# First feed-forward block of a two-layer transformer: every token through both experts under a mask, or tokens sorted by expert and one expert per pass

**Profiler page.** The page is one execution under the profiler, slowest core; times in us unless marked ns, Lnnn a source line. Parts: engine busy times, 40 slices in busy tenths (PEclk is TensorE's granted clock), DMA queues, the critical chain, the costliest instruction groups (busy, mean ns, idle before and its releaser), DMA issues. The chain is left out here.

```text
span 2207.6 us, 28630 instructions
## 1 busy us (share of the span) xinstructions
PE 1945.2 (88%) x10080; PEld 1340.2 (61%) x10080; DVE 1182.3 (54%) x3562; ACT 864.1 (39%) x1604; POOL 653.8 (30%) x710
## 2 busy tenths in 40 slices
PE   4899999999999769999996477999999999999987
PEld 3555555555655547777775344666666666666666
DVE  4555555554552244444442454657675766666664
ACT  1445554444455344444443132333333333333422
POOL 1122332323224100000000254444445454544432
PEclk7679999999999879999998666999999999999998
DMA  6432432523310030000012355142424141413222
GB/s 142 69 59 47 79 57 52 85 46 64 54 35 30 19 116 29 29 29 29 29 47 78 76 138 155 38 125 49 125 52 127 44 137 44 127 44 106 68 86 91
DMA packets 99598, 157.66 MB, mean 71 GB/s; under 512 B 10880, under 2 KB 57728, under 8 KB 99456
## 3 DMA queue, kind: packets, MB, share of 16 engines
q1 hardware_dynamic: 99456, 155.83, 29.3%
HBM read 90.78 MB, written 23.07 MB: 52 GB/s over the span
## 5 line engine op out<-in xcount | busy, mean ns | idle before, releaser
L622 DVE CUSTOM_DVE_ANT_0 l_ps<-l_ps,l_causal 128x128 f32<-128x128 f32 (+3 forms) x512 | 239.7, 515 | 140.6 <-PE l_ps L835 138.4
L732 ACT ACTIVATE l_probs<-l_ps 128x384 f32<-128x384 f32 (+1 forms) x384 | 195.3, 525 | 133.1 <-PE l_ps L848 109.6
L1951 DVE CUSTOM_DVE_ANT_0 l_ps<-l_ps,l_band 128x192 f32<-128x192 f32 (+1 forms) x512 | 163.4, 364 | 149.0 <-PE l_ps L2383 145.2
L63 PE MATMUL l_ps<-l_fxt,l_gu_ring 128*128 128x512 f32 x768 | 216.5, 419 | 0.0
L1897 POOL TENSOR_TENSOR l_h_hl<-l_hidden,l_h_hl 128x512 fp32r<-128x512 f32 x96 | 131.8, 1373 | 284.9 <-ACT l_h_hl L2289 284.9
L63 PE MATMUL f_ps<-f_xm,f_w 128*128 128x512 f32 x768 | 202.1, 400 | 5.3 <-DVE f_xm L1173 5.3
L1286 PE MATMUL f_ps<-f_h_hl,f_w 128*128 128x512 f32 x768 | 198.1, 396 | 8.3 <-DVE f_h_hl L1190 6.5
L1190 DVE TENSOR_TENSOR f_h_hl<-f_h_f,f_h_hl 128x512 fp32r<-128x512 f32 x128 | 87.5, 691 | 199.5 <-ACT f_h_hl L1230 199.5
L835 PE MATMUL l_ps<-l_k_st,l_q_st 48*128 48x128 f32 (+3 forms) x512 | 168.9, 413 | 20.9 <-issue 11.0
L848 PE MATMUL l_ps<-l_q_st,l_k_st 50*128 50x128 f32 (+3 forms) x512 | 170.5, 396 | 9.9 <-DVE l_rowmax L622 5.1
L2383 PE MATMUL l_ps<-l_k_st,l_q_st 48*128 48x192 f32 (+1 forms) x512 | 136.5, 329 | 47.8 <-issue 18.3
(11 more groups left out here) (226 smaller groups left out, 3568.0 us busy)
## 6 DMA issues: line engine op xcount, KB each, us to landing
l_gu_ring<-gu_scratch SPq DMA_DIRECT2D x64, 512.0 KB, 3.3
l_down_ring<-down_scratch SPq DMA_DIRECT2D x64, 256.0 KB, 3.2
l_q_st<-l_qk SPq DMA_DIRECT2D x96, 128.0 KB, 4.5
l_k_st<-l_qk SPq DMA_DIRECT2D x96, 128.0 KB, 6.4
l_q_st<-l_rot_hl SPq DMA_DIRECT2D x96, 128.0 KB, 4.5
l_x<-x SPq DMA_DIRECT2D x16, 512.0 KB, 4.0
l_x<-in_x_dram SPq DMA_DIRECT2D x8, 512.0 KB, 3.8
l_x_res<-in_x_dram SPq DMA_DIRECT2D x8, 512.0 KB, 3.8
```

What stands on the lines that cost most here:

```text
L63: ins = pe.matmul(out, w[:, i, k, wcols], x[:, j, k, xcols], start=(n == 0), stop=(n == 3 * blocks - 1))
L622: ins = dve.tensor_tensor_reduce(out=tile, in0=tile, in1=causal[:, S - wide:S], scale=1.0, scalar=-3.0e38, op0=ALU.add, op1=ALU.max, accum ...
L732: act.activation(probs[part][:, r, 0:wide], ps[:, w[1], 0:wide], ACT.Exp, scale=HD ** -0.5)\
L1951: ins = dve.tensor_tensor_reduce(out=tile, in0=tile, in1=band[:, off:off + wide], scale=1.0, scalar=-3.0e38, op0=ALU.add, op1=ALU.max, acc ...
```

**Starting point.**

| | before |
|---|---|
| median of 3 runs | 2212.9 us (2209.18 to 2217.19) |
| profiled execution, its own time | 2209.31 us |
| its span | 2207.6 us |
| TensorE matmul (PE) busy | 1945.2 us (88%) |
| VectorE (DVE) busy | 1182.3 us (54%) |
| ScalarE (ACT) busy | 864.1 us (39%) |
| GpSimd (POOL) busy | 653.8 us (30%) |
| mean granted TensorE clock | 0.921 of full |

**Computes.**

```python
def _L0_ffn_ref(x, gate_w, w1, b1, w2, b2, sw1, sb1, sw2, sb2):
    # D_MODEL 256, HIDDEN 1024, N_ROUTING 2
    xf = x.reshape(-1, D)
    gate_scores = xf @ gate_w.T
    gate_probs = jax.nn.softmax(gate_scores, axis=-1)
    top1 = jnp.argmax(gate_probs, axis=-1)
    one_hot = jax.nn.one_hot(top1, N_ROUTING, dtype=xf.dtype)
    masked = xf[None, :, :] * one_hot.T[:, :, None]
    h = jax.nn.relu(jnp.einsum('end,edh->enh', masked, w1) + b1[:, None, :])
    expert_out = jnp.einsum('enh,ehd->end', h, w2) + b2[:, None, :]
    routing_output = expert_out.sum(axis=0)
    shared = jax.nn.relu(xf @ sw1 + sb1) @ sw2 + sb2
    return (routing_output + shared).reshape(B, S, D)

x = L0_attn_inputs                       # (8, 512, 256)
x = _layernorm(x + _L0_attn_ref(x, ...))
x = _layernorm(x + _L0_ffn_ref(x, ...))
x = _layernorm(x + _L1_attn_ref(x, ...)) # window attention with rotary embedding
x = _layernorm(x + _L1_ffn_ref(x, ...))  # 16 experts and a shared part
```

**Patch.** In `layer0`, VectorE computes for each block of 512 tokens the sign of the difference of the two gate scores, a small matmul with triangular ones counts the tokens before each, and every token gets a place: tokens of expert 0 from the front, tokens of expert 1 from the back of 4608 places (4096 and 512 of padding, written with zeros between the two groups). GpSimd scatters x1 and the sum to these places with indirect DMAs, four of 128 rows of 1 KB for a block and each of the two tensors (64 in all), where SyncE stored each in one DMA. A plan says which expert each of nine passes of 512 places uses. What the expert that is not chosen adds, relu(b1) @ w2 + b2, is computed once in `layer0` and joins the output bias. The buffer `h_f` of `layer0` is single where it was double.

`experts0` does nine passes of 512 rows with 8 tiles each; each pass loads the 2 MB of weights of its expert, by an index that SyncE reads from the plan, into one raw buffer, and splits it in 8 pieces (ScalarE the high part, GpSimd the low part, VectorE in the first pass) into one of two sets. The gate and the masks are gone from this stage. `layer1` reads its blocks by 32 indirect gathers of 128 rows on GpSimd, and SyncE writes each gathered block back to DRAM in token order for the residual.

```diff
+EXPERTS = 2
+SEQ = B * S
+PLACES = SEQ + S
+PASSES = PLACES // S
+BLOCKS = B * NT
...
+                    if u == 1 and k == 22:
+                        st.fetch_absent()
+                    if u == 2 and k == 16:
+                        st.absent(use())
...
                             if k == 1:
-                                st.store(n - 2)
+                                st.choose(n - 2)
                             if k in (6, 7):
                                 st.transpose_f(n - 2, k - 6, use())
+                            if k == 12:
+                                st.count(n - 2, use())
+                            if k == 16:
+                                st.scatter(n - 2)
...
             n = B - 1
-            st.store(n)
             for k in range(KD):
                 st.transpose_f(n, k, use())
-            for g in GROUP_ORDER:
+            st.choose(n)
+            for i, g in enumerate(GROUP_ORDER):
                 group(n, *g)
                 while made:
                     st.halve(*made.pop())
+                if i == 4:
+                    st.count(n, use())
+                    st.scatter(n)
+                    st.set_plan()
             st.output(n)
             for pair in range(NT // 2):
                 st.total(n, pair, use())
...
+                def load_absent(self):
+                    sp.dma_start(e_b1_sb[:], e_b1).then_inc(e_in, 16)
+                    sp.dma_start(e_b2_sb[:], e_b2).then_inc(e_in, 16)
+
+                def fetch_absent(self):
+                    sp.wait_ge(common_lo, 3)
+                    for e in range(EXPERTS):
+                        view = e_w2[e].rearrange("(i j p) n -> i p j n", p=P, i=2)
+                        for i in range(2):
+                            sp.dma_start(e_w2_raw[e][i], view[i]).then_inc(e_in, 16)
+
+                def absent(self, w):
+                    released(sp, w)
+                    sp.dma_start(e_bias_out, e_bias[:]).then_inc(e_out, 16)
+
+                def count(self, n, w):
+                    self.w_c = w
+
+                def set_plan(self):
+                    released(sp, self.w_c)
+                    sp.dma_start(places_out, places[:]).then_inc(plan_out_sem, 16)
+                    sp.wait_ge(planned, 3)
+                    sp.dma_start(plan_out, plan[:]).then_inc(plan_out_sem, 16)
+                    sp.wait_ge(plan_out_sem, 32)
+                    sp.wait_ge(zeroed, 1)
+                    n0 = sp.value_load(plan_out[0:1, PASSES:PASSES + 1], min_val=0, max_val=SEQ)
+                    for rows_out in (x_sorted, sum_sorted):
+                        sp.dma_start(rows_out[bass.ds(n0, S)].rearrange("(p t) d -> p t d", p=P), x_sb[:])\
+                          .then_inc(padded, 16)
...
             class Pool(Stages):
+                def count(self, n, w):
+                    self.w_c = w
+
+                def scatter(self, n):
+                    released(pool, self.w_c)
+                    for t in range(NT):
+                        at = bass.IndirectOffsetOnAxis(places[:, n * NT + t:n * NT + t + 1], 0)
+                        pool.indirect_dma_start(x_sorted, at, x1[:, n % 2, t], None).then_inc(x1_out, 16)
+
+                w_t = [None] * 2
+
+                def total(self, m, pair, w):
+                    self.w_t[pair] = w
+
+                def store_total(self, m):
+                    for use in self.w_t:
+                        released(pool, use)
+                    for t in range(NT):
+                        at = bass.IndirectOffsetOnAxis(places[:, m * NT + t:m * NT + t + 1], 0)
+                        pool.indirect_dma_start(sum_sorted, at, x1[:, m % 2, t], None).then_inc(sum_stored, 16)
+
+                w_x = None
+
+                def transpose_x(self, n, k, w):
+                    self.w_x = w
+
+                def set_plan(self):
+                    filled(pool, self.w_x)
+                    pool.memset(x_sb[:], 0.0).then_inc(zeroed, 1)
...
             class Vector(Stages):
                 w_z = None
+
+                def fetch_absent(self):
+                    dve.wait_ge(e_in, 32)
+                    dve.tensor_scalar(e_h[:], e_b1_sb[:], 0.0, None, ALU.max).then_inc(e_relu, 1)
+                    dve.tensor_tensor(e_both[:], e_b2_sb[:, 0], e_b2_sb[:, 1], ALU.add).then_inc(e_sum, 1)
+
+                def absent(self, w):
+                    filled(dve, w)
+                    dve.wait_ge(e_sum, 1)
+                    for e in range(EXPERTS):
+                        there = ps[:, w[1], (1 - e) * KD:(2 - e) * KD]
+                        ins = dve.tensor_tensor(e_bias[:, e], there, e_both[:], ALU.add)
+                    ins.then_inc(free[w[1]], 1)
+
+                def choose(self, n):
+
+
+                    if n == 0:
+                        dve.wait_ge(gated, 1)
+                    dve.wait_ge(applied, (n + 1) * NT)
+                    dve.tensor_tensor(z_sb[:], x1[:, n % 2], gate_d[:].unsqueeze(1).broadcast_to([P, NT, D]), ALU.mult)\
+                       .then_inc(gated, 1)
+                    dve.wait_ge(gated, n + 2)
+                    dve.tensor_reduce(logit[:], z_sb[:], AX.X, ALU.add).then_inc(logits, 1)
+                    dve.wait_ge(logits, n * 3 + 1)
+                    now = first[:, BLOCKS + n * NT:BLOCKS + (n + 1) * NT]
+                    dve.tensor_scalar(now, logit[:], 0.0, None, ALU.is_ge).then_inc(logits, 1)
+                    dve.wait_ge(logits, n * 3 + 2)
+                    whole = first[:, n * NT:n * NT + 1]
+                    sliding = bass.AP(whole.tensor, whole.offset, [whole.ap[0], [1, NT + 1], [1, BLOCKS]])
+                    dve.tensor_reduce(earlier[:], sliding, AX.X, ALU.add).then_inc(logits, 1)
+
+                def count(self, n, w):
+                    blocks = slice(n * NT, (n + 1) * NT)
+                    now = first[:, BLOCKS + n * NT:BLOCKS + (n + 1) * NT]
+                    dve.scalar_tensor_tensor(away[:], now, 1.0, place_sb[:, blocks], ALU.subtract, ALU.mult)\
+                       .then_inc(counted, 1)
+                    filled(dve, w)
+                    dve.wait_ge(counted, n + 1)
+                    if n == B - 1:
+                        dve.tensor_copy(held[:], ps[0:1, w[1], NT:NT + 1]).then_inc(planned, 1)
+                        dve.tensor_copy(plan[:, PASSES:PASSES + 1], ps[0:1, w[1], NT:NT + 1]).then_inc(planned, 1)
+                    dve.tensor_tensor(places[:, blocks], ps[:, w[1], 0:NT], away[:], ALU.subtract)\
+                       .then_inc(free[w[1]], 1)
+
+                def set_plan(self):
+                    dve.wait_ge(planned, 2)
+                    dve.tensor_scalar(plan[:, 0:PASSES], steps[:], held[:], None, ALU.is_ge).then_inc(planned, 1)
...
-                    after(act, h_lo, tile - 1)
-                    act.activation(h_f[:, r], ps[:, w[1]], ACT.Relu, bias=b1_sb[:, j:j + 1]).then_inc(free[w[1]], 1)
+                    after(act, h_lo, tile)
...
+                def absent(self, w):
+                    pe.wait_ge(e_in, 6 * 16)
+                    pe.wait_ge(e_relu, 1)
+                    bank = take(w)
+                    for e in range(EXPERTS):
+                        for k in range(KD):
+                            for j in range(COMMON):
+                                half = e_w2_raw[e][j // 4]
+                                ins = pe.matmul(bank[:, e * KD + k:e * KD + k + 1], half[:, j % 4, k * P:(k + 1) * P],
+                                                e_h[:, e, j:j + 1], start=(j == 0), stop=(j == COMMON - 1))
+                    ins.then_inc(full, 1)
+
+                def count(self, n, w):
+                    bank = take(w)
+                    pe.wait_ge(logits, n * 3 + 3)
+                    pe.matmul(bank[:, 0:NT + 1], before[:, 1], earlier[:], start=True, stop=False)
+                    pe.matmul(bank[:, 0:NT], before[:, 0], first[:, BLOCKS + n * NT:BLOCKS + (n + 1) * NT],
+                              start=False, stop=True).then_inc(full, 1)
...
         def program(eng, st):
-            st.load_x(0)
-            st.transpose_x(0, True)
-            st.gate(0, True)
-            st.split(0)
-            st.mask(0, 0)
-            st.tile(0, 0)
-            st.split(1)
-            st.mask(0, 1)
-            st.tile(0, 1)
-            for n in range(LAST):
-                st.load_res(n)
-                for j in range(2, TILES0):
-                    st.tile(n, j)
-                    st.down(n, j - 2)
-                    if n == 0 and j in (2, 4):
-                        st.split(j // 2 + 1)
-                    if j == 3:
-                        st.load_x(n + 1)
-                    if j == 7:
-                        st.transpose_x(n + 1, False)
-                    if j == 9:
-                        st.gate(n + 1, False)
-                    if j == 11:
-                        st.mask(n + 1, 0)
-                st.down(n, TILES0 - 2)
-                st.down(n, TILES0 - 1)
```

(280 more changed lines are left out.)

418 lines of the change are left out of this document (171 added, 247 removed).

**Outcome.** New time over old: 0.9429, so faster.

The changed kernel takes 2086.49 us (median of 4 runs, 2084.54 to 2087.78) against 2215.05 us for the kernel before in the same comparison: a ratio of 0.9429, 95% interval 0.9404 to 0.9454. It is 5.7% faster.

The account below looks back on a forecast made before the run. TensorE was taken to bound the middle stage (busy 284.75 of 290 us). Terms: -175 matmuls, +22 weight waits, +33 indirect DMAs, +20 small additions, summing to -100 us; predicted 2112 us, range 2060 to 2165.

Parts of the forecast that it names:

- The term of the matmuls: Middle stage, TensorE: nine passes of 96 matmuls at 0.26 us each instead of 1536 take 175 us off, all on the path.
- The wait for weights: Middle stage passes: ScalarE stands until 12 to 14 us for late weights, TensorE starves shortly; 2 to 3 us per pass, +22 us.
- a quarter exposed, over both layers: 96 indirect DMAs at about 1.4 us are 134 us of GpSimd; a quarter exposed adds +33 us over both layers.
- The small additions: VectorE's choice, 32 small matmuls, the plan ending the first layer and gathers ahead of the second: an estimated +20 us.
- the 53 us given to both layers: First and second layer together: +33 us for exposed indirect DMAs on GpSimd and +20 us for choice, small matmuls, plan and gathers.
- the 153 forecast: Middle stage's net gain: 175 us of matmuls taken off, less +22 us for waits on weights.
- The way to the other side: Indirect DMAs hold GpSimd 3 us or more, mostly exposed, and each pass waits out its 9 us weight load: 2240 us; slower 0.05.

**Why the prediction was right in direction and size, and where its terms were off.**

**The main cause.** The kernel is faster because the middle stage, bound by TensorE, does 864 matmuls of 128x512 where it did 1536. It went from 423.9 to 254.7 us. A middle stage in the old arrangement with half its hidden tiles and the tokens fetched ahead took 247.7 us with no sorting at all. With only the tiles halved it took 289.8 us, because TensorE waited for the next tokens, whose fetch stood behind the last store in SyncE's queue. In the new stage the fetch of the next tokens stands behind a store too (888.30 us, the store 887.87), but 18 us ahead of the transposes that need it (906.56 us), and in the passes TensorE never waits for tokens from DRAM.

**The term of the matmuls.** The prediction divided busy time by count, 0.26 us a matmul, and took 175 us off. This was mis-sized: matmul bars overlap, and six of them start 1.40 us after the six before, 0.233 us each, so 672 fewer are 157 us. It left out what went with them: eight gate products of 1.4 us, a start of 13.4 us to the first expert matmul where it was 18.6 us, and 6.5 us of waits for VectorE at the block ends. With these, less the waits between passes (7.8 us) and the ninth pass's transposes (about 1.4 us), the sum is about 170 us; measured are 169.2. The Trainium skill (TensorE: Matmul & The Clock Gate, "Wait — 56ns, not 53.3ns?") gives 215.7 ns from start to start for 512 columns at full clock; the trace has 233 ns here, with a weight load for each matmul, and the trace decides.

**The wait for weights.** The prediction let each pass lose 2 to 3 us, 22 us in all, since ScalarE must take the first piece of the next weights while they are still on their way. ScalarE did stand, 29.1 us in seven passes, up to 5.2 us at a time. The step that failed is the next one, from a standing ScalarE to a starving TensorE: TensorE lost nothing to weights. Its only waits in the passes, 7.8 us in seven, stand at the first product of a pass and end 0.1 us after VectorE's low part of that pass's tokens (888.45 and 888.54 us in one of them), which stood behind four operations of the layer norm; the first weight piece was ready 10 us earlier. These waits the prediction didn't have. Four banks of first products, and hidden tiles already split, are what lies between ScalarE and TensorE; that they cover ScalarE's standing is argued from the program and wasn't tried.

**GpSimd.** The prediction took 1.4 us for an indirect DMA. Its bar is 0.96 to 1.10 us and the next starts 1.27 us after it, so the price was close. The Trainium skill (Perfetto Trace Analysis, "DMA Instruction — SWDGE (GPSIMD)") says that such a bar ends with the making of the descriptors and not with the transfer; the trace agrees, as the scatters land in a median of 2.4 us. The step that failed is "a quarter exposed, over both layers". In the last stage nothing was exposed: 28 of its gathers are 27.2 us of GpSimd, TensorE's waits for GpSimd's masks total 31.0 us where they were 31.3, and the stage took 1005.1 us against 1004.9. In the first stage it was not a share of their time that counted but where they stood. With plain stores in place of all 64 scatters the first stage was 26.7 us shorter, so that is what they cost, against the 33 us forecast for both layers: 11.1 us of it in the five middle blocks, 12.0 us in the stretch behind the last full block (158.5 to 146.5 us), where the last scatters stand alone, and the rest ahead of them. In the blocks eight in a row, 10 us, outlasted the masks' slack, and TensorE waited up to 1.7 us. With the eight split into two rows of four the stage was 14.2 us shorter with the same scatters: its blocks were as long as with plain stores, and the end took 154.3 us.

**The small additions.** The prediction gave 20 us to the choice, the small products, the plan and the gathers, with no row behind it. With plain stores the first stage was still 20.8 us longer than in the kernel before (799.5 against 778.8 us), so the size came out. That is luck: as follows, more than a third of it is clock and not work. The 32 one-column products alone held TensorE for 13.7 us at half clock; without them and the loads of their weights the kernel stood 11.2 us earlier right behind their place. A further 10 us build up over six blocks even with no scatter in them. In the five middle ones, 7.6 us, it goes with the clock: each had a mean granted clock of 0.96 and took 88.7 us, where the kernel before took 85.8 us in a block at full clock and 88.5 us in one at 0.96. The choice on VectorE isn't the cause by its busy time: with 15.6 us of it taken away the stage didn't get shorter. In a block that was looked at the clock fell at 358 us and the counting product started at 366 us, so that product didn't set off this fall. Whether the single buffer of hidden values or the order of the waits does wasn't tried and stays open.

**The sum.** -169.2 in the middle, +47.5 in the first stage and +0.1 in the last make -121.6 us in the two profiled executions (-128.6 us between the medians, 2215.1 and 2086.5 us), against the -100 that was forecast; 2086.5 us measured, 2112 forecast. The first stage's +47.5 came near the 53 us given to both layers, though the shares lay elsewhere; the middle stage gave 16 us more than the 153 forecast, chiefly because the 22 us for weights never came.

**The way to the other side.** An indirect DMA of 3 us and a whole weight load waited out in each pass would have made the kernel slower. It fell on both: 1.27 us, most of them unseen, and no wait of TensorE for weights. Its 2240 us wasn't worked out either: 96 indirect DMAs of 3 us, half of them exposed, are 144 us, eight waits of 9 us are 72 us, and with -175 us that is already above 2250 us.

**What to carry to other kernels.**

Price a change in the number of matmuls by the distance of their starts, not by mean busy time, and look for what takes over once the loop is short: with half the tiles in the old order, 42 us of the gain were held by a fetch that stood behind a store. Price indirect DMAs on a shared engine by the longest row that they make before work that TensorE needs, and split that row; the count matters little where the engine is idle. Where the profile names no releaser for a wait, look in the list by time for what ended just before it: seven waits that looked like a wait for weights were for an operation behind the layer norm. Keep products of one column out of TensorE's path, since each costs far more than its column: 0.43 us here, at a granted clock of 0.50.

**What the runs showed of the hardware that was not expected.**

A one-column matmul pair is not small: eight records took 1.71 us from start to start (112.36 to 114.07 us) at a granted clock of 0.50, which is 0.43 us for each product of a 128x128 32-bit block with one column. Over the 13.8 us of these products the weight loads were busy for 13.8 us, so the loading of the 128x128 block set the price and not the column.

The granted clock fell inside blocks in which TensorE was busy nearly all the time. With plain stores it had been busy 58.2 of 60 us at full clock, with no wait over 0.8 us, and was then granted 0.79 for 16 us. The falls behind TensorE's waits for the masks come on top of that one, and their size differs: in the changed kernel a wait of 1.73 us was followed by six matmuls of 2.54 us where 1.66 us is usual at full clock. Without the one-column products two waits of 1.73 us were each followed by some 16 us at 0.57 to 0.64, and the next blocks took 96.1 and 96.9 us; two waits of 1.62 us were followed by full clock, and the next blocks took 88.1 and 88.0. The two levels are 1.2 and 2.4 GHz, and these stretches mix them. With the waits taken away (plain stores, or two rows of four) every middle block took 88.7 us. What parts a wait that is followed by a fall from one that isn't stays open.

The indirect DMAs on GpSimd took 0.96 to 1.10 us each with 0.30 us between them, and gathers and scatters of 128 rows cost the same (973 ns and 970 to 1000 ns).
